# A mixture-of-experts layer on one core: the routing by groups in another order, and the shared weights staged in the ring of the experts' weights

## The edit

The shared weights are loaded after the first group's gathers have landed, into `w13`, the ring of the experts' weights, instead of into `back`, where the one-hot codes lie; the first loads of experts' weights wait until the shared weights are split. VectorE's split of them moves from the end of step 0 to the end of step 1, and the scaling of the constants stays in step 0. In each step `gated` moves behind `choose`, and `left_of_h` behind the expert code and the sums. GpSimd's remainder of group 1 moves behind all gathers, the second scores move ahead of the last gather, and ACT rounds group 1 in step 4 instead of step 2. The warm-up has 36 matmuls instead of 28.

```diff
--- before.py
+++ after.py
@@ -29,7 +29,7 @@
 HTOK = GTOK // 2
 EARLY = 1
 NB = NG // 2
-WARM = 28
+WARM = 36
 LOOPED = 4
 SPG = GTOK // C
 SLOTS = 4
@@ -149,9 +149,11 @@
         oneexp = back[:, n_pos:n_pos + n_exp].rearrange("p (a q k c) -> p a q k c", a=2, q=GT, k=TOPK)
         payload = back[:, n_pos + n_exp:].rearrange("p (a q k c) -> p a q k c", a=2, q=GT, k=TOPK)
         xe = back[:, 0:2 * XS * ROW].bitcast(F32).rearrange("p (a n) -> p a n", a=XS)
-        n_sw13, n_sw2 = 2 * KD * 2 * SINTER, 2 * len(SCH) * D
-        sw13 = back[:, 0:n_sw13].bitcast(F32).rearrange("p (k n) -> p k n", k=KD)
-        sw2 = back[:, n_sw13:n_sw13 + n_sw2].bitcast(F32).rearrange("p (m n) -> p m n", m=len(SCH))
+        n_sw13, n_sw2 = KD * 2 * SINTER, len(SCH) * D
+        w13 = sb("w13", [P, SLOTS, KD, 2 * INTER], F32)
+        w13_flat = w13[:, :, :, :].rearrange("p a k n -> p (a k n)")
+        sw13 = w13_flat[:, 0:n_sw13].rearrange("p (k n) -> p k n", k=KD)
+        sw2 = w13_flat[:, n_sw13:n_sw13 + n_sw2].rearrange("p (m n) -> p m n", m=len(SCH))
         def staging(i, a):
 
             n = GT * D
@@ -174,7 +176,6 @@
         hThi = sb("hThi", [P, len(SCH), GTOK], F32R)
         hTlo = sb("hTlo", [P, len(SCH), GTOK], F32R)
 
-        w13 = sb("w13", [P, SLOTS, KD, 2 * INTER], F32)
         w2 = sb("w2", [IH, SLOTS, 2, D], F32)
 
         ident = sb("ident", [P, P], F32)
@@ -315,6 +316,7 @@
             load_group(0)
             sp.dma_start(gate_sb[:, :, :], gate_t).then_inc(s["gate_in"], 16)
             load_group(1)
+            sp.wait_ge(wblk_in[0][1], 2 * 16)
             sp.dma_start(sw13[:, :, :], sw13_t).then_inc(s["sw_in"], 16)
             sp.dma_start(sw2[:, 0:2, :], sw2_t[0:2 * P, :].rearrange("(m p) n -> p m n", p=P)).then_inc(s["sw_in"], 16)
             sp.dma_start(sw2[0:SCH[2][1], 2, :], sw2_t[2 * P:SINTER, :]).then_inc(s["sw_in"], 16)
@@ -349,6 +351,7 @@
             clear_sums(NG - 2)
             store_scores(NB - 2)
             clear_sums(NG - 1)
+            sp.wait_ge(s["swlo_done"], 1)
             for slot in range(SLOTS):
                 load_w13(slot, slot)
                 load_w2(slot, slot)
@@ -453,12 +456,13 @@
             gather_weights(3)
             left_of_y(0, slot_of(0))
             gather_weights(4)
-            left_of_y(1, slot_of(1))
             gather_weights(5)
             scores_of(0)
             gather_weights(6)
+            scores_of(1)
             gather_weights(7)
-            for b in range(1, NB):
+            left_of_y(FILL, slot_of(FILL))
+            for b in range(2, NB):
                 scores_of(b)
 
 
@@ -596,7 +600,7 @@
                     round_shared_weights()
                 else:
                     pay(g - 1, (g - 1) % 2)
-                if g == 2:
+                if g == 4:
                     round_y(FILL, slot_of(FILL))
 
             take_rows(0, 0, 0)
@@ -825,6 +829,9 @@
                 nc.vector.tensor_tensor(sw2lo[:, 0:2, :], sw2[:, 0:2, :], sw2hi[:, 0:2, :].bitcast(F32), ALU.subtract)
                 nc.vector.tensor_tensor(sw2lo[0:m2, 2, :], sw2[0:m2, 2, :], sw2hi[0:m2, 2, :].bitcast(F32),
                                         ALU.subtract).then_inc(s["swlo_done"], 1)
+
+            def scale_constants():
+
                 dve.wait_ge(s["one_hot_const"], 1)
                 nc.vector.tensor_scalar(slot0[:, :], slot0[:, :], -HALF_CAP, None, ALU.add).then_inc(s["slot0_done"], 1)
                 nc.vector.tensor_scalar(iota_c[:, :], iota_c[:, :], STEP, None, ALU.mult).then_inc(s["iota_c_done"], 1)
@@ -836,23 +843,25 @@
 
                 u = routed(g)
                 shifted_logits(g, g % 2)
-                if u is not None:
-                    gated(0, u)
                 if g > 0:
                     slots_of(g - 1)
                     codes_of(g - 1)
                 choose(g, g % 2)
+                if u is not None:
+                    gated(0, u)
                 if g == 0:
-                    split_shared_weights()
+                    scale_constants()
                     return
-                if u is not None:
-                    left_of_h(0, u)
                 one_hot_exp(g - 1, (g - 1) % 2)
                 if g % 2 == 0:
                     sums_of(g // 2 - 1)
                 elif g == NG - 1:
                     sums_of(NB - 1)
+                if u is not None:
+                    left_of_h(0, u)
                 one_hot_pos(g - 1, (g - 1) % 2)
+                if g == 1:
+                    split_shared_weights()
 
             def left_of_w(e, slot, k):
```

## What the kernel has to compute

```python
def cond(x, subjects, weights, bias):
    out = jnp.einsum('bct,bcd->bdt', x, weights[subjects])
    return out + bias[subjects][:, :, None]

def ffn(x, gate_w, w1, w2, w3, sw1, sw2, sw3):     # E = 64, TOPK = 6, CAPACITY = 128
    xf = x.reshape(-1, D)                          # 4096 x 256
    scores = jax.nn.softmax(xf @ gate_w.T, axis=-1)
    gate_vals, idx = jax.lax.top_k(scores, TOPK)
    fe, ft = idx.reshape(-1), jnp.repeat(jnp.arange(N), TOPK)
    onehot = (fe[:, None] == jnp.arange(E)[None, :]).astype(jnp.int32)
    pos = jnp.take_along_axis(jnp.cumsum(onehot, axis=0) - 1, fe[:, None], axis=1)[:, 0]
    keep = pos < CAPACITY
    buf = jnp.full((E, CAPACITY), N).at[fe, pos].set(ft, mode='drop')
    xe = xpad[buf]                                 # xpad: xf and a row of zeros
    h = jax.nn.silu(jnp.einsum('ecd,eid->eci', xe, w1)) * jnp.einsum('ecd,eid->eci', xe, w3)
    ye = jnp.einsum('eci,edi->ecd', h, w2)
    op = ye[fe, jnp.minimum(pos, CAPACITY - 1)] * keep[:, None]
    routed = (op * gate_vals.reshape(-1)[:, None]).reshape(N, TOPK, D).sum(axis=1)
    z = jax.nn.silu(xf @ sw1.T) * (xf @ sw3.T) @ sw2.T
    return routed + z

x = x + ffn(cond(x, subjects, cond_weights, side), ...)
```

## Baseline

| | |
|---|---|
| median of 3 runs | 391.8 us (390.52 to 392.44) |
| the profiled execution | 389.69 us, its span 387.9 us |
| busy: PE, DVE, ACT, POOL | 333.0, 265.4, 201.8, 226.9 us |
| VectorE begins groups 0 to 7 (row maximum, L708) at | 20.51, 32.79, 40.29, 52.00, 66.46, 76.33, 87.23, 97.59 us |
| VectorE makes the read indices of the experts ready after | 111.20 us |
| the window from 122 to 330 us (experts) | PE busy 199.99 of 208.00 us, granted clock 1.00 |

### One profiled run, no edit

One profiled execution on the slowest core, in us unless ns is written; L12 is line 12 of the kernel. 1 busy time (PEld: TensorE's weight loads), 2 busy tenths in 40 slices (PEclk: granted clock), 3 DMA queues, 4 the chain that ended last, 5 costly groups with the idle time before them and its releaser, 6 DMA issues. The chain is left out here.

```text
span 387.9 us, 7506 instructions
## 1 busy us (share of the span) xinstructions
PE 333.0 (86%) x2310; PEld 299.8 (77%) x2310; DVE 265.4 (68%) x716; ACT 201.8 (52%) x473; POOL 226.9 (58%) x187
## 2 busy tenths in 40 slices
PE   7695968988487999999999999999999996999640
PEld 3574867877476989999899998999899985889540
DVE  0049684868985777776777767776777685744985
ACT  1274575575643555665466645665566653542300
POOL 5886058600317567877877788778787877660000
PEclk9696887689698999999999999999999999899995
DMA  5498356764767689998999999999899999549998
GB/s 171 145 335 284 109 176 188 236 191 162 226 185 230 165 193 258 247 250 244 223 238 245 261 227 220 247 252 237 224 241 258 229 239 263 93 56 297 362 362 293
DMA packets 63782, 87.91 MB, mean 227 GB/s; under 512 B 9632, under 2 KB 47232, under 8 KB 63744
## 3 DMA queue, kind: packets, MB, share of 16 engines
q1 hardware_dynamic: 50432, 66.45, 54.1%
q0 software_dynamic: 13312, 21.00, 27.3%
HBM read 60.95 MB, written 26.48 MB: 225 GB/s over the span
## 5 line engine op out<-in xcount | busy, mean ns | idle before, releaser
L485 POOL DMA_INDIRECT acc_dram<-front,idx_write x64 | 105.1, 1642 | 39.3 <-issue 18.0
L471 POOL DMA_INDIRECT back<-rows_dram,idx_read x64 | 70.6, 1103 | 27.2 <-issue 15.1
L860 DVE TENSOR_TENSOR ylo<-w,yhi 128x352 fp32r<-128x352 f32 x128 | 66.8, 523 | 5.8 <-ACT yhi L612 5.2
L1155 PE MATMUL bank<-w,front 88*128 88x256 f32 x256 | 66.3, 380 | 3.0 <-ACT front L638 2.5
L1062 PE MATMUL bank<-yhi,sw13hi 128*128 128x256 f32 (+1 forms) x192 | 56.4, 294 | 3.2 <-DVE hf L789 3.2
L1062 PE MATMUL bank<-yhi,sw13lo 128*128 128x256 f32 (+1 forms) x192 | 54.7, 285 | 0.0
L1062 PE MATMUL bank<-ylo,sw13hi 128*128 128x256 f32 (+1 forms) x192 | 54.4, 283 | 0.0
L1137 PE MATMUL bank<-yhi 128*128 128x352 f32 x128 | 50.1, 391 | 3.7 <-DVE ylo L860 3.7
L1155 PEld LDWEIGHTS bank<-w,front 88*128 88x128 f32 x256 | 45.3, 190 | 7.4 <-issue 3.8
L612 ACT CAST yhi<-w 128x704 fp32r<-128x704 f32 x64 | 50.6, 792 | 0.0
L789 DVE TENSOR_TENSOR hf<-sg,bank 128x256 f32<-128x256 f32 (+1 forms) x48 | 20.1, 418 | 43.0 <-ACT sg L560 43.0
(11 more groups left out here) (112 smaller groups left out, 714.5 us busy)
## 6 DMA issues: line engine op xcount, KB each, us to landing
w<-w_t SPq DMA_DIRECT2D x64, 352.0 KB, 4.8
w<-w_t SPq DMA_DIRECT2D x64, 176.0 KB
acc_dram<-zeros SPq DMA_DIRECT2D x15, 512.0 KB, 6.1
x_all<-x SPq DMA_DIRECT2D x8, 512.0 KB, 5.5
rows_dram<-front SPq DMA_DIRECT2D x8, 512.0 KB, 3.2
out<-x_all SPq DMA_DIRECT2D x8, 512.0 KB, 7.1
back<-acc_dram SPq DMA_DIRECT2D x6, 512.0 KB, 6.2
y_all<-acc_dram SPq DMA_DIRECT2D x6, 512.0 KB, 8.5
```

Source lines behind the costliest of these rows:

```text
L471: pool.indirect_dma_start(xe[:, slot, :], None, rows_dram, bass.IndirectOffsetOnAxis(index, 0), bounds_check=N - 1, oob_is_err=False).then ...
L485: pool.indirect_dma_start(acc_dram[a], bass.IndirectOffsetOnAxis(idx_write[:, e:e + 1], 0), ey[:, slot, :], None, bounds_check=N + CAP - 1 ...
L860: nc.vector.tensor_tensor(w13lo[slot % 2][:, k, :], w13[:, slot, k, :], w13hi[slot % 2].bitcast(F32)[:, k, :], ALU.subtract).then_inc(s["w ...
L1155: last = mm(ey_ps, ehT[0:IH, slot % 2, k, :], w2[:, slot, k, :], start=(k == 0), stop=(k == 1))
```

## Expected

The prediction took a loop between VectorE and TensorE to bound the routing, which everything behind waits for. Gains of 2 + 1 + 4.5 + 3 = 10.5 us, less 1 us, gave 382.3 us, range 376.5 to 388.

## Measured

Faster: a run takes 3.5% less time than it did.

| | before | after |
|---|---|---|
| median | 391.16 us (387.46 to 392.44, 4 runs) | 377.03 us (375.31 to 378.25, 4 runs) |
| ratio | | 0.965, 95% interval 0.9573 to 0.9728 |
| the profiled execution, its span | 389.69, 387.9 us | 378.25, 376.4 us |
| VectorE begins groups 0 to 7 at | 20.51, 32.79, 40.29, 52.00, 66.46, 76.33, 87.23, 97.59 | 16.77, 23.08, 35.20, 46.18, 55.75, 65.27, 75.96, 84.62 |
| VectorE is past the last group at | 106.30 us | 93.28 us |

The change is 14.1 us faster by the medians. The routing gives nearly all of it: in the profiled executions the first expert matmul comes 13.4 us earlier.

What follows compares the result with a forecast made beforehand.

Steps and rivals of the forecast that it cites:

- VectorE's wait for the SiLU: Routing, five groups: VectorE waits 8.7 us, would find the SiLU ready behind the choice; less than half counted, 3 us.
- That the routing bounds the start of the experts: Routing before the experts: all behind waits for the index table, so an earlier end comes off the total almost whole.
- The long group of 14.46 us: Routing, group from 52.00 to 66.46 us: GpSimd's wait for ACT's rounding delays the scores; new order gains 4.5 us.
- The start: First groups: shared weights' split without VectorE's idle, about 2 us; first gathers not sharing DMA engines, perhaps 1 us more.
- The 1 us taken off: End of the routing: gather 7 now stands behind the second scores, costing 1 us.
- The rival for a slower kernel: Routing ends about 2 us later, near 394 us, if all three conditions come; slower by over 0.5% had chance 0.05.

## Looking back

### Why the prediction was right in direction and short in size

**The main cause.** The change made the kernel 14.1 us faster (391.16 to 377.03 us) mainly because VectorE now does the slots, codes and choice of a group before it multiplies by the SiLU of the shared unit. Put into the kernel before by itself, this order took 389.31 to 382.68 us (ratio 0.9793, 0.9728 to 0.9858). Taken out of the changed kernel, it gave back three quarters of the gain: 385.83 us, ratio to before 0.9915 (0.9863 to 0.9967) instead of 0.965. The old order tied the engines into one chain: VectorE waited for the unit's SiLU, the unit stood behind rows on TensorE, and the choice that TensorE and the next steps need stood behind that wait. VectorE's wait for the SiLU in the routing was 8.7 us before, 1.4 after, and 0.6 with the order alone; ACT's wait for VectorE's codes was 12.8, 4.7 and 4.6 us. The same edit also moves the remainder of the shared unit's product (h) behind the expert code, and the two moves were not tried apart.

**The forecast as a whole.** Forecast were 9.5 us less and a time of 382.3 us; 14.1 us less and 377.03 us were measured, half a microsecond inside the range's lower end of 376.5. Two terms of the sum missed in opposite directions and partly cancelled: VectorE's order was counted too low and GpSimd's, by the best values, too high. That the sum came within its range owes something to this.

**That the routing bounds the start of the experts: right.** The first expert matmul came 13.4 us earlier, and the span ended 11.5 us earlier. The rest of that pair went in the expert phase: TensorE waited 2.16 us for the first gathered rows and ran the first products at the lower clock (0.49 us each against 0.32). From the first to the last expert matmul all the profiled runs lie between 217.8 and 221.6 us, so 2 us there can be chance of a run; the medians show nothing given back.

**VectorE's wait for the SiLU, 8.7 us of which less than half (3 us) was counted: the step that failed.** The reason given was that TensorE's chain of a group was almost as long as VectorE's and would take the rest. The wait removed was 8.1 us with the order alone, the routing from group 2 on got 6.7 us shorter (66.01 to 59.29), and the kernel 6.6 us faster by the medians. By the ratios of times the order is worth 7 to 10 us, according to what else is changed. TensorE's chain wasn't a limit of its own: parts of it were waits for VectorE, some through ACT, whose row copies stood behind payloads that waited for VectorE's codes (12.8 us from 14 to 100 us before, 17.8 us when only VectorE's order is put back into the changed kernel, 4.7 us after). TensorE's wait for ACT's row copies from 32 to 100 us was 3.0 us before and is gone after. VectorE is now busy 92% of the routing from group 2 on, against 74%.

**The long group of 14.46 us, 4.5 us counted for GpSimd's order: the mechanism right, its worth in time not found.** With GpSimd's old order put back the group was 13.78 us again, against 9.57. But the whole routing from group 2 on was only 0.8 us longer, because the remainder in its new, later place held a VectorE instruction for 3.11 us instead of 0.29, a cost that the forecast didn't have. The changed kernel with GpSimd's old order took 380.27 us (ratio 0.9722, 0.958 to 0.9864, against 0.965), a difference of 0.7% or 2.8 us that the interval doesn't separate from nothing. With VectorE's old order in place, GpSimd's new order made the routing from group 2 on 4.9 us shorter in a pair of profiled executions (67.67 to 62.79), but the times don't follow (ratios to before 0.9908 and 0.9915). No pair of times shows the full 4.5 us, though the wide interval of the first doesn't exclude it.

**The start, 3 us counted: about right, for partly wrong reasons.** With both orders put back and only the start changed, the kernel took 387.22 us against 389.31, 2.1 us less by the medians and 3.6 us by the ratio (0.9908, 0.9865 to 0.9951). The trace pair shows group 2 5.09 us earlier, but that is partly chance: with only VectorE's order changed and the old start, group 0 was at 17.99 us instead of 20.51 and group 2 at 38.23 instead of 40.29, and runs with the new start had group 0 between 16.77 and 18.42 us and group 2 between 35.20 and 37.55. What sets group 2 there is the landing of its gathers and the clock that TensorE has then: over these runs it waited 1.88 to 3.47 us for the gathers and made the 16 logits matmuls in 2.23 to 3.65 us. The load at once, against the late load, changed group 2 by 0.03 us and the time by nothing that shows (376.77 us, ratio 0.9675, 0.9535 to 0.9815); with the split put back VectorE was ready for group 2 at 36.13 us, 0.9 us behind the 35.20 us of the changed kernel (379.17 us, ratio 0.9698, 0.965 to 0.9746); the warm-up with 28 matmuls left group 0 where it was (16.80 against 16.77 us). None of them alone is shown to be the gain of the start. Staging in the other ring by itself was not tried.

**The 1 us taken off because the last group's gathers stand behind the second scores: not found.** TensorE made the last group's rows at 74.40 us with no wait for the gathers.

**The rival for a slower kernel** (late load holds ACT, split delays group 2, TensorE starves behind the last gather): none of its three conditions came. ACT rounded the shared weights at 22.72 us without a wait.

### What to carry to other kernels

When two engines wait for each other in an unrolled loop, don't judge the engine with the longest chain by its busy time: look whether its chain holds waits for the other, and count a wait that sits in front of independent work as nearly whole (here 8.1 us of wait gave 6.7). Put the operation that waits for another engine last among those that don't need it. And when an operation is moved on GpSimd, look what VectorE does at the new place, as the gain at the old place can be spent there.

### What the hardware showed that was not expected

Some VectorE instructions took much longer beside GpSimd's. The split of 1408 columns took 3.90 us in the kernel before, where GpSimd's subtracts ran at 27.45 us for 2.51 us, and 1.61 us after, where they didn't overlap. In its place the small `chosen` at 27.56 us took 2.43 us instead of 0.29, and the one at 69.73 us took 3.11 us. So the 2.29 us that the split seems to save were handed to another instruction. VectorE of the kernel after, then GpSimd:

```profile
27.56 2.43 DVE L732 TENSOR_SCALAR chosen<-left 128x256 bf16<-128x256 f32 x1
```

```profile
27.33 2.50 POOL L450 TENSOR_TENSOR ylo<-y_all,yhi 128x512 fp32r<-128x512 f32 x2
...
69.17 1.00 POOL L418 DMA_INDIRECT wblk<-table,sel_row  x1 [0.31 <-issue]
```

The second row of GpSimd says that the subtracts can't be all: the instruction at 69.73 us would have ended at 70.02 us, before the subtracts began at 70.19, and a gather was being issued then, until 70.17. Which of the two began the hold isn't shown. The 0.54 us of `chosen` at 50.63 us fall beside a gather too (50.08 us, 1.00 us), and the two codes of 2.60 us, at 43.66 and 62.75 us, beside GpSimd's scores (43.54 and 62.63 us, 1.10 us each).

The Trainium skill, SBUF — State Buffer, section "Who interferes with whom", says that VectorE and GpSimd share a port pair that one of them locks for a whole instruction; it concerns VectorE instructions in a two-port mode, and those with two inputs in SBUF beside a GpSimd instruction that reads SBUF. By that rule, the trace agrees: the held instruction ends at 72.84 us, GpSimd's at 72.68 us, while VectorE's maxima, which ran from 49.16 us within GpSimd's subtracts of 47.39 us in the kernel with GpSimd's old order, kept their 0.59 us.
